# Second attention: one reciprocal per group, a third copy on VectorE, one warm-up per step, and the last transposition ahead of a projection

### Which function is being tuned?

```python
x = x + 0.5 * _L0_ffn_ref(_layernorm(x), ...)      # mixture of 32 experts
x = x + _L0_attn_ref(_layernorm(x), ...)           # attention 0: 16 heads of 64, rotary, distance bias
x = x + 0.5 * _L0_ffn_ref(_layernorm(x), ...)
x = x + 0.5 * _L1_ffn_ref(_layernorm(x), ...)      # feed-forward with fp4 rounding
x = x + _L1_attn_ref(_layernorm(x), ...)           # attention 1, below
x = x + 0.5 * _L1_ffn_ref(_layernorm(x), ...)

def _L1_attn_ref(x, Wq, Wk, Wv, Wo):
    B, T, C = x.shape                              # 4, 512, 128
    nh, hd = 16, C // 16                           # 16 heads of 8
    q, k, v = (x @ Wq, x @ Wk, x @ Wv)             # each split into heads
    attn = jnp.einsum('bhqd,bhkd->bhqk', q, k) / jnp.sqrt(jnp.float32(hd))
    attn = attn + slopes[:, None] * (jnp.arange(T) - (BLOCK_SIZE - 1))
    masked = jnp.where(causal, attn, jnp.finfo(jnp.float32).min)
    probs = jax.nn.softmax(masked, axis=-1)
    out = jnp.einsum('bhqk,bhkd->bhqd', probs, v)
    return out @ Wo
```

### Which lines change?

- Row sums of a group are kept in 8 columns of one of two sets, and one reciprocal per group of 128x8 takes the place of 8 of 128x1. This holds for both attentions.
- In the second attention the copy of unit 3 of each group moves from ScalarE to VectorE, which then makes those of units 1, 3 and 5.
- In the first group of the second attention one warm-up stands before each transposition in place of three.
- At the end of the second attention the projection of the last group but one moves behind the last transposition and behind the products with v. The last group's output gets a place of its own (`OT_LAST`), so that its multiplication doesn't wait for that projection.
- In the first group, VectorE's `low1` (2,1) and (3,1) move one unit later, and the mask of head 3 from after unit 2 to after unit 1.

```diff
-        sums = sb("sums", [P, 4])
+        sums = sb("sums", [P, 2, NU])
+        OT_LAST = gat[:, 2, SO:2 * SO]
-        WARM_LN, WARM_COPY, WARM_TOP8, WARM_QUANT, WARM_H, WARM_STEP = 3, 4, 5, (20, 13), (7, 12, 21), 3
+        WARM_LN, WARM_COPY, WARM_TOP8, WARM_QUANT, WARM_H, WARM_STEP = 3, 4, 5, (20, 13), (7, 12, 21), 1
-        DVE_EVAC = ((), (1, 5))
+        DVE_EVAC = ((), (1, 3, 5))
@@ att_pe
             def y_tiles(n, tiles):
+                out = OT_LAST if w == 1 and n == NB[1] - 1 else OT
                 rhs = wo1[:, n, :] if w == 1 else wo0[:, n, :]
                 for t in tiles:
-                    last = e.matmul(PS[:, 7, t * P:(t + 1) * P], OT[:, t * P:(t + 1) * P], rhs,
+                    last = e.matmul(PS[:, 7, t * P:(t + 1) * P], out[:, t * P:(t + 1) * P], rhs,
...
-            if w == 1:
-                y(N - 2)
             for u in range(NU - T_LAG, NU):
                 probs_t(N - 1, u)
...
                 if i == 0:
                     rsums(N - 1)
+            if w == 1:
+                y(N - 2)
             for i, (q0, q1, bank) in enumerate(LAST[w]):
                 e.wait_ge(g_(w, "outT_ready"), N + i)
@@ att_act
-                             scale=-1.0, accum_out=sums[:, u % 4:u % 4 + 1]).then_inc(g_(w, "exp_ready"), 1)
+                             scale=-1.0, accum_out=sums[:, n % 2, u:u + 1]).then_inc(g_(w, "exp_ready"), 1)
@@ att_dve
-            def recip(n, u):
-                e.reciprocal(rsum[:, n % 2, u:u + 1], sums[:, u % 4:u % 4 + 1]).then_inc(g_(w, "recip_ready"), 1)
+            def recip(n):
+                e.wait_ge(g_(w, "exp_ready"), (n + 1) * NU)
+                e.reciprocal(rsum[:, n % 2, :], sums[:, n % 2, :]).then_inc(g_(w, "recip_ready"), 1)
...
                 if U >= ns:
                     e.wait_ge(g_(w, "exp_ready"), U - ns + 1)
-                    recip((U - ns) // NU, (U - ns) % NU)
+                if n >= 1 and u == ns - 1:
+                    recip(n - 1)
...
-                        split = {0: (1, 1), 1: (1, 0), 2: (2, 0), 3: (2, 1), 5: (3, 0), 6: (3, 1)}
+                        if n == 0 and u == 1:
+                            mask_first((3,))
+                        split = {0: (1, 1), 1: (1, 0), 2: (2, 0), 4: (2, 1), 5: (3, 0), 7: (3, 1)}
                         if n == 0 and u in split:
                             low1(*split[u])
-                        if n == 0 and u in (0, 2):
-                            mask_first((2 + u // 2,))
+                        if n == 0 and u == 0:
+                            mask_first((2,))
...
             if w == 0:
-                recip_rest()
+                recip(N - 1)
                 out_t(N - 2)
             else:
                 out_t(N - 2)
-                recip_rest()
+                recip(N - 1)
...
-                e.wait_ge(g_(w, "y_in_psum"), N - 1)
-                e.tensor_tensor(OT[:, q0:q1], PS[:, bank, 0:q1 - q0], RS[:, q0:q1], ALU.mult).then_inc(g_(w, "outT_ready"), 1)
+                if w == 0:
+                    e.wait_ge(g_(0, "y_in_psum"), N - 1)
+                e.tensor_tensor((OT, OT_LAST)[w][:, q0:q1], PS[:, bank, 0:q1 - q0], RS[:, q0:q1], ALU.mult).then_inc(g_(w, "outT_ready"), 1)
@@ att_pool
-                e.wait_ge(g_(w, "recip_ready"), (n + 1) * NU)
+                e.wait_ge(g_(w, "recip_ready"), n + 1)
```

### Where does the old version spend its time?

The page is one execution under the profiler, slowest core; times in us unless marked ns, Lnnn a source line. Parts: engine busy times, 40 slices in busy tenths (PEclk is TensorE's granted clock), DMA queues, the critical chain, the costliest instruction groups (busy, mean ns, idle before and its releaser), DMA issues. The chain is left out here.

```text
span 317.0 us, 6509 instructions; the slowest of 8 cores (313.9 to 317.0 us)
## 1 busy us (share of the span) xinstructions
PE 278.6 (88%) x2325; PEld 194.5 (61%) x2325; DVE 206.6 (65%) x623; ACT 194.8 (61%) x433; POOL 67.7 (21%) x77
## 2 busy tenths in 40 slices
PE   4856649699989999999999998999898899999876
PEld 1621337574665666666675775858767777766755
DVE  3492473338877868586844533788579678777674
ACT  4530893347798877969698873420634667999631
POOL 6000000006563434526160110002001024300000
PEclk9985768789999999999999999999999999999999
DMA  7999999800974728495779999960110000000000
GB/s 181 320 321 355 332 343 283 305 1 17 178 149 92 164 82 198 164 219 155 185 162 253 301 359 341 340 240 4 42 44 0 3 0 2 0 2 2 2 0 19
DMA packets 15526, 48.80 MB, mean 154 GB/s; under 512 B 2214, under 2 KB 5606, under 8 KB 11526
## 3 DMA queue, kind: packets, MB, share of 16 engines
q1 hardware_dynamic: 15302, 48.26, 52.1%
q10 hardware_dynamic: 192, 0.12, 0.2%
HBM read 37.23 MB, written 0.13 MB: 118 GB/s over the span
## 5 line engine op out<-in xcount | busy, mean ns | idle before, releaser
L1231 ACT ACTIVATE scr<-SS,nmax 128x512 f32<-128x512 f32 (+1 forms) x96 | 65.7, 685 | 8.1 <-DVE nmax L1362 8.0
L1072 PE MATMUL PS<-ident,scr 128*128 128x128 f32 x352 | 55.2, 276 | 0.8 <-DVE PT L980 0.6
L1072 PEld LDWEIGHTS PS<-ident,scr 128*128 128x128 f32 x352 | 41.1, 140 | 23.3 <-issue 17.5
L289 PE MATMUL PS<-ident 128*128 128x128 f32 x320 | 44.5, 291 | 3.4 <-DVEq L235 1.7
L289 PEld LDWEIGHTS PS<-ident 128*128 128x128 f32 x320 | 41.6, 204 | 6.7 <-DVEq L235 2.1
L1362 DVE CUSTOM_DVE_ANT_0 SS<-PS,W 128x512 f32<-128x512 f32 x64 | 43.4, 677 | 0.9 <-PE PS L1018 0.7
L1342 DVE RECIPROCAL rsum<-sums 128x1 f32<-128x1 f32 x96 | 15.3, 161 | 28.0 <-PE PS L1025 14.8
L340 PE MATMUL PS<-W,hTm 128*8 128x128 f32 x512 | 17.5, 288 | 9.0 <-DMA W<-in_w 8.6
L320 PE MATMUL PS<-W,mTm 128*8 128x256 f32 x256 | 18.7, 440 | 7.2 <-DMA W<-in_w 6.3
L982 ACT ACTIVATE PT_even<-PS 128x512 f32<-128x512 f32 x32 | 19.0, 593 | 8.8 <-PE PS L1072 8.7
L982 ACT ACTIVATE PT_odd<-PS 128x512 f32<-128x512 f32 x32 | 19.0, 593 | 8.6 <-PE PS L1072 8.6
(11 more groups left out here) (238 smaller groups left out, 550.7 us busy)
## 6 DMA issues: line engine op xcount, KB each, us to landing
W<-in_w SPq DMA_DIRECT2D x31, 1024.0 KB, 15.6
KH_odd<-gat SPq DMA_DIRECT2D x16, 128.0 KB, 3.0
KL_odd<-low_bits SPq DMA_DIRECT2D x16, 128.0 KB, 3.5
wqkv<-in_wqkv SPq DMA_DIRECT2D x1, 1536.0 KB, 24.4
KH_even<-gat SPq DMA_DIRECT2D x12, 128.0 KB, 2.9
KL_even<-low_bits SPq DMA_DIRECT2D x12, 128.0 KB, 3.4
W<-in_w SPq DMA_DIRECT2D x2, 512.0 KB, 35.5
QS_odd<-scr SPq DMA_DIRECT2D x8, 128.0 KB, 4.0
```

The lines of the kernel that those rows point to most:

```text
L289: e.matmul(PS[:, bank, 0:P], ident[:, :], ident[:, :], start=True, stop=True)
L1072: last = e.transpose(PS[:, 2 + u % 2, k * P:(k + 1) * P], PP[:, u % 4, k * P:(k + 1) * P], ident[:, :])
L1231: e.activation(PP[:, u % 4, 0:wd_], scaled(U)[:, 0:wd_], ACT.Exp, bias=nmax[:, u % 4:u % 4 + 1], scale=-1.0, accum_out=sums[:, u % 4:u % 4 ...
```

### What were the times without the change?

| | before |
|---|---|
| time, median of 3 runs (us) | 319.49 (318.79 to 319.92) |
| time of the profiled execution (us) | 318.84 |
| span of its slowest core, core 1 (us) | 317.0 |
| spans of the 8 cores (us) | 313.9 to 317.0 |
| granted TensorE clock, mean of a core | 0.957 to 0.968 |
| PE busy | 278.6 us (88%) |
| PEld busy | 194.5 us (61%) |
| DVE busy | 206.6 us (65%) |
| ACT busy | 194.8 us (61%) |
| POOL busy | 67.7 us (21%) |

### What happened to the run time?

The edit saved 1.0% of the run time.

| | before | changed |
|---|---|---|
| time, median (us) | 320.12 | 317.50 (316.52 to 318.34) |
| ratio to before, 95% interval | | 0.9895 (0.9864 to 0.9926) |
| profiled execution: time; span of its slowest core (us) | 318.84; 317.0 | 317.80; 316.1 |
| PE / DVE / ACT busy (us) | 278.6 / 206.6 / 194.8 | 277.6 / 201.8 / 192.7 |
| granted clock, mean of a core | 0.957 to 0.968 | 0.946 to 0.967 |

A forecast was written before the change was run, and what follows sets the result against it. The prediction took the VectorE-ScalarE loop to bound the second attention's first group, and ScalarE, then TensorE, its later groups. Gains of 0.5 + 0.6 + 0.4 + 0.5 = 2.0 us took 319.5 to 317.5 us, 8 in 10 between 315.8 and 319.6.

The forecast's parts named there:

- The first attention won't move: First attention, 115 to 175 us: no change, as TensorE is busy for all 60.00 us and VectorE for 40.55.
- Reciprocals and copy in the first group, 0.5 us: Second attention's first group, VectorE-ScalarE loop: losing 8 reciprocals (1.2 us) and gaining a 0.69 us copy saves 0.5 us.
- Warm-ups, a third of 1.8 us, 0.6 us: Second attention's first group: sixteen fewer warm-ups free 1.8 us of TensorE, mostly filling waits; a third, 0.6 us, counted.
- Six records of 0.67 us in all: Chain reading behind the warm-up term: six warm-ups taking 0.67 us, 0.11 us each.
- Later groups, 0.4 us in three: Second attention's three later groups: ScalarE fullest, TensorE the next floor, third copy waiting for a transposition; 0.4 us gained.
- a window of 5 us: Later groups: ScalarE busy 4.73 of 5 us, called the fullest engine, with TensorE at 4.42.
- TensorE's idle 0.58 us of that window: Later groups: 0.58 us idle in 5, taken as about 0.5 us per 7.9 us group, 1.5 us in all.
- shorter by 0.56 us per group: Later groups: VectorE's work was to shrink by 0.56 us per group.
- The end, 0.5 us: End of second attention: moving the projection's 0.71 us from ahead of the last transposition, partly into waits, gains 0.5 us.
- The fear that the third copy holds up the scores, 321.6 us: Second attention's four groups: copy waits and delayed scores cost 5.2 us against 3.1 gained; slower by over 0.3%, chance 0.12.

### Why the direction was right and the sum too small

The forecast said 317.5 us and 2.0 us of gain, all in the second attention. The kernel took 317.5 us; beside the runs of before in the same series the gain is 3.4 us (2.4 to 4.4). That the level agrees to the tenth is luck: the runs of before lay at 320.1 us in that series, and not at 319.5, and the largest term of the gain was missing while others were counted too high. By the starts of instructions in the profiles, which are exact to some hundredths, the second attention gained 2.9 us, from 40.77 to 37.86, where 2.0 were counted: 2.12 us in its first group, 0.11 in the next two, 0.68 at the end.

**The main cause was not in the forecast's sum.** The largest part of the gain is the order of VectorE's small instructions in the first group of the second attention: two low parts of the keys one unit later, and the mask of one head one unit earlier. With this order alone the kernel before takes 0.9929 of its time (0.9899 to 0.9960), and the first group 14.68 us in place of 16.11: 1.43 us of the 2.9. Undone in the changed kernel it costs 1.39 us. The forecast named no term for it. Two of the three moves, each put back alone in the changed kernel, cost 0.74 and 0.77 us, in sum a little more than the 1.39. The third, the low part of the keys of the last head group but one, was never put back alone, so its share isn't shown.

- The low part of the last keys stood ahead of a unit's scores on VectorE and waited there 0.99 us for ScalarE's high part. The scores behind it on VectorE came only after it, and ScalarE's next exponential sat for them. With this one instruction put back the wait is 0.63 us, ScalarE's exponential sits 1.46 us, and the first group is 0.74 us longer. The Trainium skill has the rule behind it in "PSUM — Partial Sum Buffer", Engine vs sequencer instructions: the queues of ScalarE, VectorE and GpSimd are strictly first in, first out. The trace agrees, by that 0.63 us ahead of the moved instruction and none when it stands behind the scores.
- The mask of one head took 0.88 us where it was, begun while a 1.89 us mask of GpSimd ran, and 0.35 us where it is now. With it put back it takes 0.87 us again, ends 0.15 us after GpSimd's instruction, and the first group is 0.77 us longer. The Trainium skill gives a mechanism for this in "SBUF — State Buffer", SBUF: two separate sides: VectorE in a two-port mode and GpSimd take one port pair as an exclusive lock for a whole instruction, and the other blocks. The trace agrees in that the mask ends right after GpSimd's instruction; which mode the mask ran in, no run here shows. Not every instruction of VectorE is held up so: beside the next GpSimd mask of 1.89 us (262.25 to 264.14 in the changed kernel, core 4) a copy from PSUM at 262.40 took its usual 0.69 us.

The steps of the forecast, one by one:

- *The first attention won't move, since TensorE is busy for all of 60 us.* Right but for 0.2 us: 122.5 us before, 122.3 after, though VectorE lost 1.6 us of work in those 60 us. With the reciprocals put back it is 122.4 us.
- *Reciprocals and copy in the first group, 0.5 us.* The sum is nearly right and both of its terms are too large: the reciprocals put back cost 0.57 us and not the 1.2 us of their durations, and the third copy costs 0.13 us and not 0.69, so 0.44 us in sum. The step that failed is to take a duration for the time that an instruction adds. Put back, the reciprocals add 0.59 us to VectorE's busy time in this group (13.26 against 12.67), because they overlap their neighbours, and that is what the loop pays. The third copy adds 0.61 us of busy time (12.67 against 12.06 with two), and most of that fills waits of VectorE, which sits 1.32 us in this group in place of 1.80.
- *Warm-ups, a third of 1.8 us, 0.6 us.* The result fits, 0.57 us with three put back and 0.34 us with one per step alone in the kernel before, but the count under it was wrong. Six records of 0.67 us in all, ahead of one transposition, were read as six warm-ups of 0.11 us; they are the three that the code asks for, of two records each: the profile's count of this matmul falls from 320 to 288 for sixteen warm-ups less. A warm-up costs TensorE 0.22 us and sixteen 3.6 us, of which about a sixth was on the loop. So the share was overrated and the work underrated, each by a factor of two. The Trainium skill says in "FP8 and Floating Point Precision", TensorE Precision Notes, that true FP32 takes four passes through the array. By that, an estimate from the page is 4 x 128 / 2.4 GHz = 0.21 us, and the trace agrees with 0.67 / 3 = 0.22 us.
- *Later groups, 0.4 us in three.* Measured 0.05 to 0.06 us per group, and with two copies in the changed kernel the groups keep their 7.82 us to 0.01. The chain is TensorE's, and leaves it once per group, for 1.77 us before and 1.71 us after, through the copy of unit 5, an output's multiplication and the next scores on VectorE. The relief of ScalarE, 0.49 us per group, touches no link of it; the reciprocal did, and gave the 0.06 us. The step that failed is to take idle TensorE time as gain without asking which wait makes it. The readings under it were off too. ScalarE was called the fullest engine by a window of 5 us; over a whole group of 7.88 us it was busy for 7.32 us and TensorE for 7.30. TensorE's idle 0.58 us of that window would be 0.9 us of a group, not 0.5; over the whole group it is 0.58 us. And VectorE did not get shorter by 0.56 us per group but longer by 0.17, from 6.16 to 6.33: the third copy added 0.51 us and the reciprocals gave back only 0.37.
- *The end, 0.5 us, for the projection's 0.71 us that leave the place ahead of the last transposition.* Measured 0.68 us. The projection put back costs 0.63 us, 0.13 more than counted, and taking the third copy away 0.40 us, which the forecast did not count there at all: without it the end goes through ScalarE. They overlap.
- *The fear that the third copy holds up the scores, 321.6 us.* It did not come about: twelve copies waited 4.5 us in all where eight had waited 5.1 us, and the only cost is the 0.13 us of the first group.

What stays open: the stretch between the two attentions, whose code the change does not touch, is 60.8 us on most cores in the kernels with a reciprocal per unit and 61.1 in those with one per group. The runs show it each time and no run explains it. It takes back 0.3 us, about what the first attention gives. The stretches sum to about 2.9 us; the 3.4 us of the ratio lies above that, and its interval, 2.4 to 4.4 us, holds both.

### What carries over to other kernels?

Read a diff for moved lines as well as for its announced parts: on an engine that works in order, an instruction that waits for another engine belongs behind the work that is ready, and where it stands can be worth more than how long it takes. Look at the longest instance of a short instruction, not at its mean; one of 0.88 us among three of 0.35 us told of a collision with GpSimd that the forecast could have priced. Read busy shares over whole periods of a loop, and the price of a short instruction from how VectorE's busy time changes or from start to start, not from its duration. And of an engine with a high share, ask whether the chain passes through the instruction that is to go; here 0.49 us less per group on ScalarE, busy for 7.32 of 7.88 us, gave nothing.

### What did the runs show that was not expected?

In two of the ten profiles (the changed kernel with two copies, and with a reciprocal per unit) cores 0 and 1 ran the second attention at a lower granted clock, while the other six kept 1.00. TensorE had been busy for all of 253 to 256 us at 1.00 when it fell. The busy time by stretch of core 0 with two copies:

```profile
253.00:256.00 3.00, 3.00 (x18) 2.37 (x17) 2.15 (x6) 1.95 (x4) 0.00 (x0) 1.00 0.00 0
...
257.00:258.00 1.00, 1.00 (x3) 0.45 (x2) 0.97 (x4) 0.32 (x3) 0.00 (x0) 0.81 0.00 0
```

0.81 is neither of the two levels of 1.2 and 2.4 GHz. The Trainium skill has it in "TensorE: Matmul & The Clock Gate", Seeing it yourself: a peak-current limiter takes a whole die to 13/16 of the clock, 0.81, once three of its cores run dense matmuls. The trace agrees in the figure, and not in the extent: of the four cores of the die only 0 and 1 fell, and 2 and 3 stayed at 1.00. With two copies a later group took 8.6 us at 0.81 and 7.82 us on the other cores, a tenth more for a fifth less clock.

In one more profile, of the changed kernel with the old order of the first group and the projection back ahead of the last transposition, the clock of cores 1 and 2 fell to 0.50, the lower level of 1.2 GHz, within the first group. TensorE had waited much before, busy for 0.94 of 2 us (core 2):

```profile
260.00:262.00 2.00, 0.94 (x5) 0.66 (x5) 1.94 (x7) 1.01 (x3) 2.00 (x5) 1.00 0.00 0
...
264.00:266.00 2.00, 1.71 (x7) 1.18 (x5) 1.52 (x4) 1.44 (x5) 0.00 (x0) 0.50 0.00 0
```

The first group took 15.57 and 15.68 us on these two cores and 15.38 to 15.39 us on the other six, which kept 1.00 although core 4 for one had the same 0.94 of 2 us. No core fell in the kernel before, with three warm-ups per step, nor in the changed kernel, nor with one warm-up alone in the kernel before. So one warm-up per step held the clock here, but not in every profile; what decides it is not shown.
